# Second attention layer: heads in pairs, separate queries and keys, 64-row score matmuls

## The chip, the cores and the metric

The kernel runs on one core of one Trainium2 chip. The metric is the device time of one execution in microseconds (us). Three runs of the kernel before give 1429.86 as the median, 1425.5 to 1430.58. The engines are called TensorE (PE), VectorE (DVE), ScalarE (ACT), GpSimd (POOL) and SyncE (SP).

## What is computed

A small language-model tower on 4 x 512 tokens, width 128: an embedding, a causal attention layer, a merged feed-forward layer, a second attention layer without a mask, and a mixture of 64 experts, each behind a layer norm and added to the residual. The change lies in the second attention:

```
H, D = 8, 64                                  # heads, width of a head
q, k, v = x @ w_q, x @ w_k, x @ w_v           # x: normed residual, 512 tokens of 128 in each of 4 batches
s = (q / sqrt(D)) @ k.T                       # per batch and head, 512 x 512, no mask
e = exp(s - max(s));  p = e / sum(e)
y = concat_heads(p @ v) @ w_out + b_out
h = h + y
```

## The kernel before

Everything is kept transposed, 128 features on the partitions and 512 tokens of a batch on the free axis. Numbers are split into a high part (float32r, rounded) and a low part, and each product is three matmuls, high x high, high x low and low x high, in the helper `three` (L175 to L177).

Both attention layers are one sequence of 64 heads, NH = 64, of which heads 0 to 31 belong to layer 1 (width 128, causal) and heads 32 to 63 to layer 2 (width 64). Each engine has a function `step(n)` that writes its part of step n by hand; the engines run their own lists and meet only at semaphores. In layer 2 the weights of a head are combined first, in `heads` (L1190): w_q w_k^T into one 128 x 128 matrix, w_v w_out into another, at four places of layer 1 given by HEADS (L228). A head then goes through these pieces:

- `query` (L1336): combined matrix times x, three matmuls of 512 columns into bank 0; ScalarE copies the high part (L616), VectorE subtracts it for the low part (L1009).
- `scores(n, k)` (L1351): chunk k of 128 queries against x, three matmuls over 128 rows (L1363, L1364, L1367), into bank 1 or 2 in turn. VectorE takes the maximum (`top`, L1023), ScalarE the exponential with its sum (`exps`, L626). The next use of the bank waits for the exponential (`exp`).
- The reciprocal of the sums (L1036, three instructions a head) goes to GpSimd, which multiplies chunks 0 to 2 by it (`shares_of`, L406); VectorE multiplies chunk 3 (`last_product`, L1042).
- `turn(m, k)` (L1382): four transposes of 128 x 128 into bank 3 or 4; ScalarE copies the high part (`part`, L635), VectorE subtracts for the low part (L1030).
- `values` (L1401): x times the combined value matrices of two heads, six matmuls of 256 columns (ScalarE L612, VectorE L1004).
- `mix(r, k)` (L1386): three matmuls of 512 columns that add the head to the batch's sum in bank 6 or 7.

In step n TensorE works on the scores of head n, transposes head n-1 and mixes head n-2. Between these pieces each step has three places, "a", "b" and "c", at which `beside` puts side work by a table: the feed-forward layer of the batches that are through layer 1 (FFN), for batch b in steps 8(b+1)+2 to 8(b+1)+17, and the router of the batches that are through layer 2 (ROUTER). So steps 32 to 49 of layer 2 carry feed-forward work of batches 2 and 3, and steps 42 to 63 carry the router of batches 0 to 2. Weight modulation (`modulate`, L875, VectorE) is eight passes over 1029 columns in steps f = 6 to 8 of a batch. When VectorE has added the last head's sum (L1053), the router of the last batch and the experts follow.

## Time and profile before

| | us |
|---|---|
| median of three runs | 1429.86 |
| the profiled execution, its own time | 1433.83 |
| span of its trace | 1432.0 |
| TensorE busy (matmuls) | 1349.0 |
| VectorE busy | 1231.0 |
| ScalarE busy | 1004.8 |
| GpSimd busy | 625.2 |
| mean granted clock of TensorE | 0.973 |

The span divides by time: embedding and first norm up to about 47, layer 1's heads up to 332, layer 2's heads up to 685, the last batch's router and the experts after that. Busy time is an average over these parts; what the change does is read from the part of layer 2. Ends of matmuls are modelled and overlap the next matmul, so the spacing of starts tells more than a duration.

### The profile page before, as it was taken

The numbers are of one execution on the slowest core, as the hardware profiler recorded it, in microseconds if no ns is written. First come the engines' busy times: TensorE is split into PE (matmuls) and PEld (weight loads), VectorE is DVE, ScalarE is ACT, GpSimd is POOL, SyncE is SP. The second block draws the span as 40 slices with busy tenths as digits, with TensorE's granted clock in tenths as the row PEclk, the third lists the DMA queues.
The fourth block names the chain that finished last, engine by engine and source line by source line (L and its number), as shares of the span: only waits on it lengthen the run. The fifth ranks groups of instructions, "written<-read, shape, count | busy, mean of one in ns | idle before, by whom it ended". The sixth has DMA issues, their size and how long they took to land.

```text
span 1432.0 us, 20362 instructions
## 1 busy us (share of the span) xinstructions
PE 1349.0 (94%) x6598; PEld 1102.3 (77%) x6598; DVE 1231.0 (86%) x1936; ACT 1004.8 (70%) x1595; POOL 625.2 (44%) x684
## 2 busy tenths in 40 slices
PE   5899889898998999998699999999999999999998
PEld 4688777786876878787478888888888888888886
DVE  5688868778788788888589999999999999999998
ACT  6676565565766667676467777777777777777776
POOL 0334345344454434242324555455554555445540
PEclk9899989899999999999799999999999999999999
DMA  5200000000000000000123323333233332233231
GB/s 173 89 1 1 1 1 1 1 19 15 8 1 8 2 1 1 1 1 1 39 80 128 130 110 110 111 133 122 110 110 118 137 111 110 110 128 128 110 139 59
DMA packets 22716, 95.17 MB, mean 66 GB/s; under 512 B 3008, under 2 KB 4544, under 8 KB 14272
## 3 DMA queue, kind: packets, MB, share of 16 engines
q1 hardware_dynamic: 22656, 94.42, 18.2%
q8 instruction: 32, 0.52, 0.1%
q14 instruction: 28, 0.23, 0.1%
HBM read 92.83 MB, written 1.57 MB: 66 GB/s over the span
## 4 chain that ended last, share of the span: by engine, by line
PE 78%; DVE 14%; ACT 4%; issue 2%; DMA 1%; POOL 0%; SPq 0%; DVEq 0%; ACTq 0%
PE banks L175 21%; PE banks L176 21%; PE banks L177 21%; PE banks L1382 5%; DVE arena_f L875 3%; DVE arena_f32r L1030 2%; PE banks L1367 2%; PE banks L1364 2%; PE banks L1363 2%; DVE banks L1021 2%; DVE small L1023 1%; DVE arena_f32r L1004 1%; DVE arena_f32r L1009 1%; ACT arena_f32r L635 1%; DMA arena_f<-in_a 1%
## 5 line engine op out<-in xcount | busy, mean ns | idle before, releaser
L1104 DVE TENSOR_TENSOR arena_f<-arena_f 128x1024 f32<-128x1024 f32 x256 | 351.3, 1372 | 29.6 <-DMA arena_f<-comb 15.0
L1100 DVE TENSOR_TENSOR arena_f32r<-arena_f,arena_f32r 128x1024 fp32r<-128x1024 f32 x256 | 346.8, 1355 | 14.5 <-ACT arena_f32r L672 9.2
L696 ACT ACTIVATE arena_f<-banks,arena_f 128x1024 f32<-128x1024 f32 x252 | 282.4, 1120 | 81.5 <-PE banks L177 81.5
L672 ACT ACTIVATE arena_f32r<-arena_f 128x1024 fp32r<-128x1024 f32 x256 | 272.8, 1066 | 77.6 <-PE banks L177 76.2
L421 POOL TENSOR_TENSOR arena_f32r<-arena_f,constants 128x256 fp32r<-128x256 f32 x128 | 169.1, 1321 | 345.1 <-DMA arena_f<-in_ew 327.4
L175 PE MATMUL banks<-arena_f32r 128*128 128x512 f32 (+3 forms) x784 | 313.6, 400 | 1.2 <-DVE arena_f32r L1100 1.1
L406 POOL TENSOR_TENSOR arena_f<-arena_f,small 128x512 f32<-128x512 f32 (+2 forms) x192 | 176.7, 935 | 303.8 <-DVE small L1036 303.8
L177 PE MATMUL banks<-arena_f32r 128*128 128x512 f32 (+3 forms) x784 | 301.5, 385 | 0.0
L176 PE MATMUL banks<-arena_f32r 128*128 128x512 f32 (+3 forms) x784 | 301.5, 385 | 0.0
L175 PE MATMUL banks<-normed_hi,arena_f32r 128*128 128x512 f32 x596 | 246.0, 413 | 6.6 <-ACT arena_f L677 5.7
L177 PE MATMUL banks<-normed_hi,arena_f32r 128*128 128x512 f32 x596 | 239.2, 401 | 0.0
L176 PE MATMUL banks<-normed_lo,arena_f32r 128*128 128x512 f32 x596 | 239.0, 401 | 0.0
L626 ACT ACTIVATE arena_f<-banks,small 128x512 f32<-128x512 f32 (+3 forms) x256 | 155.4, 607 | 118.2 <-DVE small L1021 57.4
L1030 DVE TENSOR_TENSOR arena_f32r<-banks,arena_f32r 128x512 fp32r<-128x512 f32 (+3 forms) x256 | 150.6, 589 | 51.2 <-ACT arena_f32r L635 46.2
L424 POOL TENSOR_TENSOR arena_f32r<-arena_f,arena_f32r 128x256 fp32r<-128x256 f32 x128 | 189.3, 1479 | 10.0
L635 ACT ACTIVATE arena_f32r<-banks 128x512 fp32r<-128x512 f32 (+3 forms) x256 | 131.9, 515 | 77.3 <-PE banks L1382 76.1
L175 PEld LDWEIGHTS banks<-arena_f32r 128*128 128x128 f32 x784 | 149.9, 191 | 35.5 <-issue 3.4
L176 PEld LDWEIGHTS banks<-arena_f32r 128*128 128x128 f32 x784 | 149.4, 191 | 31.4 <-issue 3.6
L177 PEld LDWEIGHTS banks<-arena_f32r 128*128 128x128 f32 x784 | 148.7, 190 | 28.9
L1382 PE MATMUL banks<-constants,arena_f 128*128 128x128 f32 x832 | 139.0, 282 | 33.2 <-DVE arena_f32r L1030 28.5
L1382 PEld LDWEIGHTS banks<-constants,arena_f 128*128 128x128 f32 x832 | 105.3, 144 | 65.2 <-issue 34.2
L175 PEld LDWEIGHTS banks<-normed_hi,arena_f32r 128*128 128x128 f32 x596 | 114.1, 191 | 30.5 <-ACT arena_f L677 6.5
(183 smaller groups left out, 1834.2 us busy)
## 6 DMA issues: line engine op xcount, KB each, us to landing
arena_f<-comb SPq DMA_DIRECT2D x63, 1024.0 KB, 4.8
arena_f<-in_ew SPq DMA_DIRECT2D x64, 257.0 KB, 2.7
arena_f<-in_ffn SPq DMA_DIRECT2D x1, 4630.5 KB, 14.0
arena_f<-in_a SPq DMA_DIRECT2D x1, 2048.0 KB, 11.7
arena_f<-in_tok SPq DMA_DIRECT2D x1, 1024.0 KB, 4.9
arena_f<-in_a SPq DMA_DIRECT2D x4, 256.0 KB, 7.4
out<-residual SPq DMA_DIRECT2D x2, 512.0 KB, 2.7
comb<-arena_f SPq DMA_DIRECT2D x1, 512.0 KB, 4.2
```

The lines of the kernel that those rows point to most:

```text
L175: pe.matmul(o, w_hi, x_hi, start=start, stop=False, **kw)
L176: pe.matmul(o, w_hi, x_lo, start=False, stop=False, **kw)
L177: return pe.matmul(o, w_lo, x_hi, start=False, stop=stop, **kw)
L406: P.tensor_tensor(PB[i][:, k, 0:w], PB[i][:, k, 0:w], RDEN[:, 4 * i + k:4 * i + k + 1].to_broadcast([128, w]), ALU.mult)\
L421: P.tensor_tensor(WHI[i][:, c], WRAW[i][:, c], ONE.to_broadcast([128, 256]), ALU.mult)\
L424: P.tensor_tensor(WLO[i][:, c], WRAW[i][:, c], WHI[i][:, c].bitcast(F32), ALU.subtract)\
L672: A(HHI[k % 2], HG[k % 4], ACT.Copy).then_inc(s["hh"], 1)
L696: g = A(HG[k % 4], bank(4 + 2 * (k % 2), 2), ACT.Gelu, bias=WRAW[i][:, 512 + k // 2:513 + k // 2])
L1030: V.tensor_tensor(PTLO[k][:, lo:512], bank(3 + k % 2)[:, lo:512], PTHI[k][:, lo:512].bitcast(F32), ALU.subtract).then_inc(s["pt_lo"], 1)
L1100: V.tensor_tensor(HLO[k % 2], HG[k % 4], HHI[k % 2].bitcast(F32), ALU.subtract).then_inc(s["hl"], 1)
L1104: V.tensor_tensor(HG[k % 4], HG[k % 4], CB[i][:, 1024 * (k % 2):1024 * (k % 2) + 1024], ALU.mult)\
L1382: ins = pe.transpose(bank(3 + k % 2)[:, 128 * c:128 * (c + 1)], PB[m % 2][:, ORDER[l].index(c), 128 * j:128 * (j + 1)], ident)
```

## The change

Layer 2 no longer combines w_q and w_k. SyncE loads both (`WQK`, two DMAs more at the start and two later), `heads` on ScalarE and VectorE only splits them into high and low parts, and TensorE makes two weight matmuls per pair of heads instead of four. `query` of an even n now makes the 64-row keys of two heads (128 rows together), of an odd n their queries.

Heads n and n+1 go together through steps n and n+1. `pair_scores(n, u)` takes one chunk of 128 queries and makes both heads' scores, head n on rows 0 to 63 and head n+1 on rows 64 to 127, into banks 1 and 2: six matmuls over 64 rows, the two heads in turn. An even step takes query chunks 0 and 1 of both heads, an odd step chunks 2 and 3. So a pair is transposed two steps later and mixed three steps later (`turned_head`, `mixed_head`), the tail has one step more, and the shares live in twelve slots for three steps (`shares_at`, `place_of`). GpSimd multiplies all four chunks of a layer-2 step; VectorE's last product is gone there, and there are two reciprocals of two columns each. `step` runs for layer 1 only, with a second query at its end; `pair_step` runs for layer 2. The router's normalisation moves one step later, its last transposes to (7, "c") and (8, "a"), and the place of head pair 3 from step 33 to 32. ScalarE waits once, ahead of step 32, for the weights of head pair 2. SyncE's first expert weights wait for the last modulation instead of head pair 3, and some buffers move.

```diff
 def shares_of(n):
-    for k in range(3):
+    for k in range(3 + l):
-        pool.wait_ge(s["rden"], 3 * n + max(k, 1))
+        pool.wait_ge(s["rden"], reciprocals_before(n) + (max(k, 1) if l == 0 else 1 + k // 2))
...
 def query(n):
-    l, h, c = layer(n), n % H, chunk(n)
+    l, c = layer(n), chunk(n)
+    h = n % H if l == 0 else (n + 1 - 2 * (n % 2)) % H
...
+    if n > B * H and n % 2:
+        pe.wait_ge(s["q_lo"], n)
+    elif n > B * H:
+        pe.wait_ge(s["u_lo"], n - 2)
...
+def pair_scores(n, u):
+    j = 2 * (n % 2) + u
+    qs = slice(128 * j, 128 * (j + 1))
+    if n % 2 == 0 and u == 0:
+        pe.wait_ge(s["q_hi"], n + 2)
+    for t, (q, k) in enumerate(((QHI[1], QHI[0]), (QHI[1], QLO[0]), (QLO[1], QHI[0]))):
+        if n % 2 == 0 and u == 0 and t:
+            pe.wait_ge(s["q_lo"], n + t)
+        for i in range(2):
+            rows = slice(64 * i, 64 * (i + 1))
+            if t == 0:
+                pe.wait_ge(s["exp"], 4 * n + 2 * u + i - 1)
+            ins = pe.matmul(bank(1 + i), q[rows, qs], k[rows, :], start=t == 0, stop=t == 2)
+            if t == 2:
+                ins.then_inc(s["s_mm"], 1)
...
 def turn(m, k):
+    elif k == 0 and m % 2 == 0:
+        pe.wait_ge(s["p_pool"], products_before(m + 1) + 3)
     elif k == 0:
-        pe.wait_ge(s["p_pool"], 3 * m + 3)
-    if k == (3 if l == 0 else 0):
+        pe.wait_ge(s["p_pool"], products_before(m) + 4)
+    if (l, k) == (0, 3):
         pe.wait_ge(s["p_done"], m + 1)
```

The new order of TensorE, the conditions at both ends of the layer left out (m is the head that is turned, r the one that is mixed):

```
even n: pair_scores(n, 0); mix(r, 0); turn(m, 0); mix(r, 1); turn(m, 1); values(n - 2)
        pair_scores(n, 1); beside(n, "a"); mix(r, 2); turn(m, 2); values(n - 1)
        beside(n, "b"); mix(r, 3); turn(m, 3); beside(n, "c")
odd n:  pair_scores(n, 0); mix(r, 0); turn(m, 0); mix(r, 1); turn(m, 1)
        pair_scores(n, 1); query(n + 1); beside(n, "a"); mix(r, 2); turn(m, 2)
        beside(n, "b"); query(n + 2); mix(r, 3); turn(m, 3); beside(n, "c")
```

The order of the engines changes at every step of layer 2. On TensorE a step begins with two chunks of scores, of one head before (rows L1363 to L1367, each over 128 rows), followed by the first mixing and the first transposes. Before:

```order
L1363 MATMUL banks<-normed_hi,arena_f32r 128x512 [waits exp,q_hi]
L1364 MATMUL banks<-normed_lo,arena_f32r 128x512
L1367 MATMUL banks<-normed_hi,arena_f32r 128x512 [waits q_lo]
L1363 MATMUL banks<-normed_hi,arena_f32r 128x512 [waits exp]
L1364 MATMUL banks<-normed_lo,arena_f32r 128x512
L1367 MATMUL banks<-normed_hi,arena_f32r 128x512
L175 MATMUL banks<-arena_f32r 128x512 [waits pt_lo]
L176 MATMUL banks<-arena_f32r 128x512
L177 MATMUL banks<-arena_f32r 128x512
L1382 MATMUL banks<-constants,arena_f 128x128 [waits pt_lo,p_done,p_pool]
```

The same place in an even step now, with L1530 the 64-row score matmul of `pair_scores`, L176 to L178 the mixing and L1550 the transposes:

```order
L1530 MATMUL banks<-arena_f32r 128x512 [waits exp,q_hi]
L1530 MATMUL banks<-arena_f32r 128x512 [waits exp]
L1530 MATMUL banks<-arena_f32r 128x512 [waits q_lo]
L1530 MATMUL banks<-arena_f32r 128x512
L1530 MATMUL banks<-arena_f32r 128x512 [waits q_lo]
L1530 MATMUL banks<-arena_f32r 128x512
L176 MATMUL banks<-arena_f32r 128x512 [waits pt_lo]
L177 MATMUL banks<-arena_f32r 128x512
L178 MATMUL banks<-arena_f32r 128x512
L1550 MATMUL banks<-constants,arena_f 128x128 [waits pt_lo,p_pool]
```

Six matmuls stand where six stood, but they are one chunk of two heads instead of two chunks of one; the wait for VectorE's last product (`p_done`) is gone.

On VectorE a step of layer 2 before, from a head's first maximum (L1023) to its last, with subtractions of transposed shares (L1030), reciprocals (L1036) and the query's low part (L1009):

```order
L1023 TENSOR_REDUCE small<-banks 128x1 [waits s_mm]
L1030 TENSOR_TENSOR arena_f32r<-banks,arena_f32r 128x512 [waits pt_hi]
L1023 TENSOR_REDUCE small<-banks 128x1 [waits s_mm]
L1030 TENSOR_TENSOR arena_f32r<-banks,arena_f32r 128x512 [waits pt_hi]
L1036 RECIPROCAL small<-small 128x2 [waits exp]
L1030 TENSOR_TENSOR arena_f32r<-banks,arena_f32r 128x512 [waits pt_hi]
L1009 TENSOR_TENSOR arena_f32r<-banks,arena_f32r 128x512 [waits q_hi]
L1023 TENSOR_REDUCE small<-banks 128x1 [waits s_mm]
L1030 TENSOR_TENSOR arena_f32r<-banks,arena_f32r 128x512 [waits pt_hi]
L1036 RECIPROCAL small<-small 128x1 [waits exp]
L1023 TENSOR_REDUCE small<-banks 128x1 [waits s_mm]
```

An even step now, with L1099 the maximum, L1106 the subtraction of transposed shares, L1115 the reciprocal and L1084 the values' low part (x2 marks two in a row):

```order
L1099 TENSOR_REDUCE small<-banks 128x1 [waits s_mm] x2
L1106 TENSOR_TENSOR arena_f32r<-banks,arena_f32r 128x512 [waits pt_hi] x2
L1115 RECIPROCAL small<-small 128x2 [waits p_pool,exp]
L1106 TENSOR_TENSOR arena_f32r<-banks,arena_f32r 128x512 [waits pt_hi]
L1084 TENSOR_TENSOR arena_f32r<-banks,arena_f32r 128x512 [waits u_hi]
L1099 TENSOR_REDUCE small<-banks 128x1 [waits s_mm] x2
L1106 TENSOR_TENSOR arena_f32r<-banks,arena_f32r 128x512 [waits pt_hi]
L1115 RECIPROCAL small<-small 128x2 [waits p_pool,exp]
L1084 TENSOR_TENSOR arena_f32r<-banks,arena_f32r 128x512 [waits u_hi]
```

The maxima moved together in twos, and no subtraction of transposed shares stands between the two any more.

On ScalarE in layer 2 before, exponentials (L626) and copies of transposed shares (L635) alternate, with a query (L616) and values (L612):

```order
L626 ACTIVATE arena_f,small<-banks,small 128x512 [waits nmax]
L635 ACTIVATE arena_f32r<-banks 128x512 [waits av,pt_mm]
L626 ACTIVATE arena_f,small<-banks,small 128x512 [waits nmax]
L635 ACTIVATE arena_f32r<-banks 128x512 [waits av,pt_mm]
L616 ACTIVATE arena_f32r<-banks 128x512 [waits q_mm]
L635 ACTIVATE arena_f32r<-banks 128x512 [waits av,pt_mm]
L626 ACTIVATE arena_f,small<-banks,small 128x512 [waits nmax]
L612 ACTIVATE arena_f32r<-banks 128x512 [waits av,u_mm]
```

An even step now, with L657 the exponential, L666 the copy and L647 the values:

```order
L657 ACTIVATE arena_f,small<-banks,small 128x512 [waits nmax] x2
L666 ACTIVATE arena_f32r<-banks 128x512 [waits av,pt_mm] x2
L647 ACTIVATE arena_f32r<-banks 128x512 [waits av,u_mm]
L657 ACTIVATE arena_f,small<-banks,small 128x512 [waits nmax] x2
L666 ACTIVATE arena_f32r<-banks 128x512 [waits av,pt_mm]
L647 ACTIVATE arena_f32r<-banks 128x512 [waits av,u_mm]
L666 ACTIVATE arena_f32r<-banks 128x512 [waits av,pt_mm]
```

The exponentials moved together in twos ahead of the copies, and the third copy moved behind the second two of them, where it had stood ahead.

## Rows read from the trace of the kernel before

**Rows 1.** The page, chain that ended last, shares of the span by engine.

```profile
PE 78%; DVE 14%; ACT 4%; issue 2%; DMA 1%; POOL 0%; SPq 0%; DVEq 0%; ACTq 0%
```

**Rows 2.** Windows: length; busy PE, PEld, DVE, ACT, POOL; granted clock; DMA share, GB/s.

```profile
332.00:345.00 13.00, 8.57 (x50) 7.05 (x50) 12.15 (x21) 6.35 (x16) 6.65 (x16) 0.98 0.00 1
345.00:352.00 7.00, 6.64 (x23) 5.76 (x24) 6.00 (x9) 3.91 (x10) 2.04 (x2) 0.54 0.00 0
...
366.40:422.40 56.00, 55.97 (x315) 46.72 (x314) 44.04 (x85) 38.33 (x84) 27.16 (x45) 1.00 0.00 1
422.40:446.50 24.10, 19.16 (x104) 14.81 (x102) 22.66 (x39) 12.59 (x28) 11.62 (x20) 1.00 0.02 5
...
537.60:675.10 137.50, 132.55 (x750) 109.69 (x747) 118.61 (x297) 96.00 (x229) 52.31 (x70) 1.00 0.00 1
...
566.10:574.80 8.70, 8.70 (x51) 7.32 (x50) 7.27 (x16) 6.44 (x15) 3.88 (x5) 1.00 0.01 2
```

**Rows 3.** Timeline, TensorE in a step of layer 2: start, duration, instruction.

```profile
548.42 0.39 PE L1364 MATMUL banks<-normed_lo,arena_f32r 128*128 128x512 f32 x1
548.66 0.40 PE L1367 MATMUL banks<-normed_hi,arena_f32r 128*128 128x512 f32 x1
...
550.73 0.60 PE L1382 MATMUL banks<-constants,arena_f 128*128 128x128 f32 x4
551.08 0.48 PE L175 MATMUL banks<-normed_hi,arena_f32r 128*128 128x512 f32 x1
...
554.77 0.28 PE L175 MATMUL banks<-arena_f32r,normed_hi 128*128 128x256 f32 x1
554.89 0.28 PE L176 MATMUL banks<-arena_f32r,normed_hi 128*128 128x256 f32 x1
```

**Rows 4.** Timeline, TensorE around the 64-row weight matmuls of `heads`.

```profile
352.18 0.29 PE L176 MATMUL banks<-arena_f32r,normed_hi 128*128 128x256 f32 x1
352.31 0.27 PE L177 MATMUL banks<-arena_f32r,normed_lo 128*128 128x256 f32 x1
352.51 0.48 PE L1201 MATMUL banks<-arena_f 64*128 64x128 f32 x2
```

**Rows 5.** Timeline, VectorE and ScalarE in the step of rows 3.

```profile
548.39 0.69 DVE L1023 TENSOR_REDUCE small<-banks 128x1 f32<-128x512 f32 x1
...
549.00 0.68 DVE L1030 TENSOR_TENSOR arena_f32r<-banks,arena_f32r 128x512 fp32r<-128x512 f32 x1
549.12 0.69 ACT L626 ACTIVATE arena_f<-banks,small 128x512 f32<-128x512 f32 x1 [0.83 <-DVE small L1023]
...
550.23 0.60 ACT L635 ACTIVATE arena_f32r<-banks 128x512 fp32r<-128x512 f32 x1 [0.33 <-PE banks L1382]
...
550.72 0.68 ACT L626 ACTIVATE arena_f<-banks,small 128x512 f32<-128x512 f32 x1
...
550.86 0.69 DVE L1030 TENSOR_TENSOR arena_f32r<-banks,arena_f32r 128x512 fp32r<-128x512 f32 x1 [0.57 <-ACT arena_f32r L635]
...
551.38 0.60 ACT L635 ACTIVATE arena_f32r<-banks 128x512 fp32r<-128x512 f32 x1
```

**Rows 6.** Groups by line, 330 to 600: count, busy us, mean ns, idle before.

```profile
L406 POOL TENSOR_TENSOR arena_f<-arena_f,small 128x512 f32<-128x512 f32 x72 | 73.9, 1042 | 115.6 <-DVE small L1036 115.6
```

**Rows 7.** Chain in order of time, layer 2: start, length, what.

```profile
358.31 0.60 DVE small L1023
...
418.42 1.20 DVE arena_f L875
...
671.84 0.79 DVE arena_f L930 x4
```

**Rows 8.** Timeline: layer 2's first maximum, a second softmax, the last head sum.

```profile
332.01 0.68 DVE L1023 TENSOR_REDUCE small<-banks 128x1 f32<-128x512 f32 x1
...
667.34 1.43 ACT L553 ACTIVATE arena_f<-arena_f,small 128x64 f32<-128x64 f32 x4
...
684.81 0.69 DVE L1053 TENSOR_TENSOR residual<-banks,residual 128x512 f32<-128x512 f32 x1 [1.88 <-PE banks L177]
```

More of the change, by code:

```diff
@@ L646, in step @@
+            def step(n):
+                exps(n, 0)
+                if n >= 1:
+                    part(n - 1, 0)
+                exps(n, 1)
+                if n >= 1:
+                    part(n - 1, 1)
+                query(n + 1)
                 beside(n, "a")
-                if second:
-                    part(2)
-                if first:
-                    exps(2)
+                if n >= 1:
+                    part(n - 1, 2)
+                exps(n, 2)
                 beside(n, "b")
-                if first:
-                    values(n)
-                    exps(3)
@@ L661, in _ @@
             query(0)
-            for n in range(NH + 1):
+            for n in range(B * H):
                 step(n)
+            act.wait_ge(s["side_read"], until("heads", 2))
+            for n in range(B * H, NH + 2):
+                pair_step(n)
             last = B - 1
@@ new lines, in part, with over @@
+            def part(m, k):
+                l = layer(m)
+                lo = first_query(l, ORDER[l][k])
+                dve.wait_ge(s["pt_hi"], 4 * m + k + 1)
+                V.tensor_tensor(PTLO[k][:, lo:512], bank(3 + k % 2)[:, lo:512],
+                                PTHI[k][:, lo:512].bitcast(F32), ALU.subtract).then_inc(s["pt_lo"], 1)
+            def over(n, lo, hi):
+                i = n % 2
+                dve.wait_ge(s["exp"], 4 * n + hi)
+                if n >= B * H + 2:
+                    dve.wait_ge(s["p_pool"], products_before(n - 2) + hi)
+                V.reciprocal(RDEN[:, 4 * i + lo:4 * i + hi], DEN[:, 4 * i + lo:4 * i + hi]).then_inc(s["rden"], 1)
@@ L1056, in step @@
-                if second:
+                    add_heads(batch(n) - 1)
+                top(n, 1)
+                if n >= 1:
                     part(n - 1, 0)
-                if first:
-                    over(0, 2)
-                if second:
+                over(n, 0, 2)
+                if n >= 1:
                     part(n - 1, 1)
-                if n + 1 < NH:
-                    query(n + 1)
-                if first:
-                    top(2)
+                query(n + 1)
+                top(n, 2)
```

420 lines of the change are left out of this document (291 added, 129 removed).

## The prediction

> **What bounds the kernel now.** I read the chain of waits first, then the busy time by window, then the timeline of single steps. The chain says TensorE 78%, VectorE 14%, ScalarE 4% [rows 1]: TensorE is the bound, but not everywhere. The change touches only the second layer's heads, so its stretch is what counts: from the first score maximum of that layer at 332.01 to the last addition of a head sum at 684.81 [rows 8], 352.8 us. The experts' stretch after it is the same code, and so is the first layer.
>
> Inside the stretch the windows show two regimes [rows 2]. From 366.4 to 422.4 and from 537.6 to 675.1 TensorE is busy 100% and 96% of the time: it sets the time, and a step without side work takes 8.70 us with TensorE busy for all of it. From 422.4 to 446.5, where VectorE also builds the modulated weights, VectorE is busy 22.66 of 24.10 us and TensorE 19.16: VectorE sets the time. A change that takes work from TensorE therefore pays only down to the point where VectorE, or the hand-over between VectorE and ScalarE, ends last.
>
> **TensorE, part by part.** A full 512-column matmul is followed by the next after 0.23 us (548.42 to 548.66), four transposes take 0.35 (550.73 to 551.08), and 256-column matmuls, each with its own weight load, follow one another after 0.12 [rows 3]. Per head the kernel issues 12 score matmuls, 12 mixing, 3 query, 6 value matmuls (256 columns) and 16 transposes: 27 x 0.23 + 6 x 0.12 + 4 x 0.35 = 8.3, and about 0.1 for each first matmul after a change of type makes 8.6 to 8.7, which is the clean step. After, the 12 score matmuls of a step have 64 rows each, two heads' in turn. No row shows two matmuls on different rows of the array. Bounds: wholly side by side, six cost 3 x 0.23 = 0.70; one after the other, 6 x 0.233 = 1.40. I take 0.73, six starts 0.12 apart, since the nearest rows with a weight load for each short matmul are spaced so. A step then loses 2.77 - 1.46 = 1.3 us of TensorE time.
>
> Against this stands the change of the array's shape. The 64-row matmuls that exist today start 0.20 after a matmul whose neighbours are 0.12 to 0.13 apart [rows 4], so entering costs 0.08; leaving is taken the same. Two score blocks per step make four changes, 0.3 to 0.4 us, and a clean step of TensorE comes to 7.7. The Trainium skill, "TensorEngine Tiling (Array Packing)", Key Properties, states that changing the tiling mode drains TensorE, which speaks against many small blocks. If a drain were the 0.17 by which a matmul outlasts its spacing (0.40 against 0.23) [rows 3], four would cost 0.7 and a step 8.0; the row shows half of that, and either way the steps below hide it except where TensorE is full, some eight steps, 2 to 3 us.
>
> **VectorE and ScalarE, walked through.** From the timeline [rows 5]: a VectorE pass over 512 columns lets the next start after 0.61; an exponential starts 0.73 after the maximum it needs began; an exponential holds ScalarE for 0.66, a copy for 0.49; a VectorE subtraction starts 0.63 after the copy that feeds it. VectorE has 10 such passes in a step (4 maxima, 4 subtractions of transposed shares, 2 of queries or values) and loses the last product (about half a us) and one of three reciprocals: 6.2 us after, against 6.8. But the order is new. Both engines now do two heads' maxima, then two exponentials, and only then the copy that VectorE's next subtraction needs.
>
> Even step, VectorE's first maximum at 0: second 0.6; subtraction left over from the head before 1.2 to 1.8; exponentials 0.73 and 1.39; copy 2.05 to 2.65; so VectorE waits 0.88 and subtracts at 2.68; reciprocal, subtraction, values, done at 4.56; maxima 4.56 and 5.16, done 5.76; exponentials 5.29 and 5.95, copy 6.61 to 7.21; VectorE waits 1.48; subtraction 7.24, reciprocal, values, end 8.52. The scores of the next step are ready by then (last exponential read at 6.7, plus 1.1). Odd step: the same first half; then a query's subtraction fills part of the second wait, leaving 0.88; the second query closes a loop (matmuls wait for the first query's low part, then copy, low part, score matmuls) that delays the next maximum by another 0.75: 8.71. A pair costs **17.23**, 8.6 a head, although TensorE needs only 7.7. That is no better than today's 8.70 clean step. The gain is in steps where TensorE carries side work, since the matmuls beside the heads now fit into its slack.
>
> **GpSimd** takes four products of 1.04 each [rows 6] instead of three; it is busy 3.88 us of a clean step now [rows 2], so some 5 of 8.6: nothing waits. Without that cover the first transpose of an even step would wait for product three. The new waits (reciprocals for products two steps back, ScalarE for the weights of head pair 2) are met long before. The extra DMAs for queries and keys are small and early: nothing. The four weight-combining matmuls per pair that become two save under 0.3 us in all.
>
> **The sum**, against the 352.8 us of today:
> Steps 32 and 33: 26.3 now (332.0 to 358.3) [rows 7]. After: 1.2 for the second query ahead, then VectorE work of 9.4 and 7.9 (three and two weight modulations at 1.20 [rows 7] and fewer subtractions, as no transposed shares exist in step 33) with waits of 1.1 and 1.9: 21.5.
> Steps 34 to 49: 8 pairs x 17.23 = 137.8. Added: normalisation passes on VectorE at places without a wait, twelve of 0.6, 7; weight modulations of the last batch beyond the waits, 7.6; hidden-layer activations that stand ahead of the exponentials on ScalarE, two passes of 0.6 each time, of which 0.8 to 1.4 with the wait for their matmuls shows in each of four steps, 4.6; the 12 matmuls of "down" (2.8) ahead of the next scores, twice, 4.7; one step of dropping (replacing takes 0.79 in each of three places [rows 7], finding about half a us more, an estimate) with the second softmax's exponentials, 1.43 in a row [rows 8], in front, 4.3; smaller ones, 3. Total 169, against 179.3.
> Steps 50 to 63: 7 pairs x 17.23 = 120.6, and twice (router passes 1.6, preparation 0.4, dropping with softmax 3.4, shares 0.6) = 12: 132.6, against 137.5.
> Tail: one more step of transposes and mixing, because a pair is turned two steps later: 4 x (3 x 0.23 + 0.35 + 0.1) = 4.6, on 9.7 today (675.1 to 684.8): 14.3.
> Clock: after 13 us with TensorE busy for two thirds, the window 345 to 352 shows a granted clock of 0.54 [rows 2], its lower level, 1.2 instead of 2.4 GHz; 7 x 0.46 = 3.2 us lost. TensorE idles more now, so I add 4 for one or two more such falls.
> 21.5 + 169 + 132.6 + 14.3 + 4 = 341.4: **11 us less**. The profiled execution took 1433.83 (span 1432.0), 4 above the median of 1429.86; the difference is applied to the median: **1418**.
>
> **The rivals.** (1) The halves don't overlap, so the change does not do what it says. A block costs 1.40 instead of 0.73. For it: no row shows overlap. Against: the halves share neither rows nor output bank. In a pair the odd step's second exponential waits 0.7 longer and the others 0.4 together: 1.1 x 16 = 18, and where TensorE is full 0.8 x 8 = 6 more: 1442, **slower**. It decides from a start-to-start of about 0.17. The Trainium skill, "TensorE: Matmul & The Clock Gate", Part 3, states that matmuls in distinct row groups run concurrently, which is the forecast's side; no row here shows it. (2) The order eats the gain: VectorE waits behind two exponentials and a copy three times a pair in full and once in part, and any side work on ScalarE lengthens that. If a pair takes 18.0 instead of 17.23, 15 pairs give 11.5 back: 1430, no change. For it: in the steps where VectorE sets the time today, 1.44 of 24.10 us are still lost to waits [rows 2]. (3) The clock falls in every step that VectorE stretches: at 3.2 each, six more make 1437. For it the 0.54 window; against it, the stretch 422.4 to 446.5 kept 1.00 with TensorE busy 80%. (4) The waits close up, since copies may be ready earlier than walked, and steps come near TensorE's 7.7 plus side work: 15 us more gain, 1403.
>
> **How the numbers follow.** Forecast 0.42 (own range 1408 to 1428; 0.37 of it faster, 0.05 same); rival 1 0.15, slower; rival 2 0.18, same; rival 3 0.12 (0.08 slower, 0.04 same); rival 4 0.13, faster. That gives faster 0.50, same 0.27, slower 0.23, where 0.5%, about 7 us, is what a measurement of this kernel can tell from no change. The range takes in rivals 1 to 4 at their prices: 1402 to 1444.
>
> **What the profile after would show.** Score matmuls of 64 rows in starts about 0.12 apart (0.23 would be rival 1). A clean pair of steps of 17 to 17.5 us with TensorE busy under 95% and VectorE waiting for ScalarE's copies where today ScalarE waits for transposes. No products on VectorE in layer 2 and none of GpSimd's waited for. A stretch of about 342 from first maximum to last head sum, with the gain before 540 rather than after. The prediction is wrong if a clean step falls below 8.2 or stays above 9.0, or if the granted clock in the stretch drops below 0.93.

## The result, and the profile after

| | us | runs |
|---|---|---|
| kernel before, median (lowest to highest) | 1425.5 (1424.29 to 1430.58) | 7 |
| changed kernel, median (lowest to highest) | 1436.12 (1434.62 to 1440.4) | 7 |
| ratio, 95% interval | 1.0070 (1.0051 to 1.0089) | |
| profiled execution, before: time, span | 1433.83, 1432.0 | 1 |
| profiled execution, after: time, span | 1435.13, 1433.4 | 1 |

The changed kernel is **slower by 0.7%, 10 us**; 1418 was forecast. Beside each experiment stands its ratio to the kernel before, measured on the same chip; 0.001 is 1.4 us. The profiled execution of before is 8 us above that kernel's median, so differences between two single traces are read to a few us only.

Some of what lies between the two traces comes ahead of the change. The same pass of VectorE in the first layer (it takes up the gates of batch 2's feed-forward layer), in the traces of before and of after; timeline, start, duration, instruction:

```profile
320.08 0.16 DVE L867 TENSOR_TENSOR small<-banks,arena_f 128x8 f32<-128x8 f32 x1
```

```profile
314.02 0.16 DVE L947 TENSOR_TENSOR small<-banks,arena_f 128x8 f32<-128x8 f32 x1
```

The kernel before is 6.1 us behind there, with a granted clock of 0.95 since 60 us, where after had 0.98. From this pass to the last head sum before takes 364.7 us and after 372.7: these 8.0 are the loss as the traces show it, 2.3 ahead of the second layer's first maximum and 5.7 behind it.

The chain of work that ended last, shares of the span by engine (beside [rows 1]), has less TensorE and more ScalarE:

```profile
PE 74%; DVE 15%; ACT 7%; issue 3%; POOL 0%; DMA 0%; DVEq 0%; ACTq 0%
```

The layer's stretch begins and ends at other times, as in [rows 8]; timeline, start, duration, instruction:

```profile
328.24 1.29 DVE L1099 TENSOR_REDUCE small<-banks 128x1 f32<-128x512 f32 x2 [0.98 <-PE banks L1530]
...
686.72 0.69 DVE L1130 TENSOR_TENSOR residual<-banks,residual 128x512 f32<-128x512 f32 x1 [1.44 <-PE banks L178]
```

That is 358.5 us instead of 352.8; from there to the end both spans have about the same length (746.7 and 747.2). Windows (columns as in [rows 2]): from the first maximum of steps 32, 34 and 50, from 671.30 to the last head sum (the tail), and the whole stretch with the last addition; then two stretches of the same kind of before, steps 34 to 49 and the whole:

```profile
328.24:355.49 27.25, 19.89 (x78) 13.51 (x79) 20.17 (x29) 10.65 (x27) 11.66 (x16) 0.69 0.00 1
355.49:538.17 182.68, 167.13 (x922) 121.71 (x920) 138.43 (x281) 117.97 (x267) 100.27 (x150) 0.96 0.02 7
538.17:671.30 133.13, 126.81 (x734) 91.64 (x735) 106.03 (x258) 91.47 (x225) 65.99 (x84) 0.99 0.00 1
671.30:686.72 15.42, 14.75 (x81) 11.82 (x79) 9.39 (x25) 6.89 (x12) 0.20 (x1) 0.89 0.00 0
328.24:687.41 359.17, 328.57 (x1811) 238.67 (x1811) 274.70 (x588) 226.98 (x530) 178.74 (x250) 0.95 0.01 4
```

```profile
358.23:539.31 181.08, 171.70 (x935) 140.60 (x934) 148.29 (x313) 118.93 (x267) 83.68 (x135) 0.98 0.01 4
332.01:685.50 353.49, 331.49 (x1811) 272.28 (x1811) 293.49 (x653) 230.28 (x530) 145.82 (x224) 0.98 0.01 4
```

VectorE lost 18.8 us of work (293.5 to 274.7) and its idle time grew by 24.5 (60.0 to 84.5). Where that went stands in its waits: us in total, times, longest, in the stretch of after, then of before.

```profile
DVE arena_f32r L1106 <- ACT arena_f32r L666: 59.9, 64, 2.9
DVE small L1099 <- PE banks L1530: 11.6, 16, 1.3
```

```profile
DVE arena_f32r L1030 <- ACT arena_f32r L635: 36.2, 69, 1.9
DVE small L1023 <- PE banks L1367: 3.9, 9, 1.0
```

The first line is VectorE's subtraction of transposed shares waiting for ScalarE's copy, 23.7 us more; the second is a maximum waiting for scores, 16 times 0.7. Four of these lie in steps 32 and 33; in steps 50 to 63 six of the seven even steps begin with 0.59 of it, which is the loop of the second query (0.75 in the walk).

TensorE around a block of six 64-row matmuls, beside [rows 3, 4]:

```profile
541.09 0.28 PE L177 MATMUL banks<-arena_f32r,normed_hi 128*128 128x256 f32 x1
541.21 0.28 PE L178 MATMUL banks<-arena_f32r,normed_lo 128*128 128x256 f32 x1
541.41 0.97 PE L1530 MATMUL banks<-arena_f32r 64*128 64x512 f32 x6
542.32 0.50 PE L176 MATMUL banks<-arena_f32r 128*128 128x512 f32 x1
542.65 0.40 PE L177 MATMUL banks<-arena_f32r 128*128 128x512 f32 x1
```

Six take 0.97 with the 0.40 of the last, so starts are 0.115 apart: the halves do overlap. But the matmul after 541.21 was due at 541.33, the first mixing matmul starts at 542.32, and its successor 0.33 instead of 0.23 later: 0.99 + 0.10 = 1.09 for the block, where the prediction had 0.73 + 0.16 = 0.89.

VectorE in an even step, 556.12 to 565.81, with ScalarE's part of the first half behind it (beside [rows 5]):

```profile
556.12 1.29 DVE L1099 TENSOR_REDUCE small<-banks 128x1 f32<-128x512 f32 x2 [0.59 <-PE banks L1530]
557.33 0.68 DVE L1106 TENSOR_TENSOR arena_f32r<-banks,arena_f32r 128x512 fp32r<-128x512 f32 x1
558.82 0.69 DVE L1106 TENSOR_TENSOR arena_f32r<-banks,arena_f32r 128x512 fp32r<-128x512 f32 x1 [0.81 <-ACT arena_f32r L666]
...
560.70 1.28 DVE L1099 TENSOR_REDUCE small<-banks 128x1 f32<-128x512 f32 x2
563.39 0.69 DVE L1106 TENSOR_TENSOR arena_f32r<-banks,arena_f32r 128x512 fp32r<-128x512 f32 x1 [1.41 <-ACT arena_f32r L666]
...
564.07 0.14 DVE L920 TENSOR_SCALAR small<-banks 128x4 f32<-128x4 f32 x1
564.24 1.05 DVE L923 TENSOR_SCALAR small<-small 128x4 int32<-128x4 int32 x1
565.21 0.68 DVE L1084 TENSOR_TENSOR arena_f32r<-banks,arena_f32r 128x512 fp32r<-128x512 f32 x1
```

```profile
556.85 0.69 ACT L657 ACTIVATE arena_f<-banks,small 128x512 f32<-128x512 f32 x1 [1.31 <-DVE small L1099]
...
557.53 0.68 ACT L657 ACTIVATE arena_f<-banks,small 128x512 f32<-128x512 f32 x1
...
558.19 1.17 ACT L666 ACTIVATE arena_f32r<-banks 128x512 fp32r<-128x512 f32 x2
```

Maximum, two exponentials, then the copy, 2.07 us after the maximum: the walk had 2.05. The waits of 0.81 and 1.41 are the walked 0.88 and 1.48. The side work (0.14 + 1.05) stands behind the wait, not in it, and the step is 9.69 instead of the 8.54 of an even step without any: all of it adds.

Step lengths, first maximum to first maximum by the two timelines:

| step | 32 | 33 | 36 | 39 | 44 | 47 | 50 | 51 | 52 | 53 |
|---|---|---|---|---|---|---|---|---|---|---|
| before | 12.02 | 14.20 | 11.94 | 12.40 | 11.97 | 12.23 | 9.08 | 9.67 | 9.24 | 8.94 |
| after | 15.09 | 12.16 | 12.64 | 13.71 | 12.09 | 12.31 | 8.54 | 9.41 | 9.69 | 9.40 |

No kind of step became shorter by what the forecast needed, and the tail is a loss by itself. The place in after that corresponds to 675.1 in before is 672.01, where two subtractions follow the last dropping pass (675.03 in before); from there the tail is 14.7 instead of 9.8.

### The profile page after: what moved, and what is told of

The parts are those of the page before. It is cut to its first block, busy times and chain, and to the rows that moved or that the text cites. A ratio compares the mean times of both kernels' runs of the same rounds, so it can differ in the third digit from the quotient of the medians.

```text
span 1433.4 us, 20356 instructions
## 1 busy us (share of the span) xinstructions
PE 1342.0 (94%) x6582; PEld 1065.1 (74%) x6582; DVE 1215.3 (85%) x1876; ACT 1001.6 (70%) x1599; POOL 667.9 (47%) x716
## 4 chain that ended last, share of the span: by engine, by line
PE 74%; DVE 15%; ACT 7%; issue 3%; POOL 0%; DMA 0%; DVEq 0%; ACTq 0%
PE banks L176 21%; PE banks L177 20%; PE banks L178 20%; PE banks L1550 4%; PE banks L1530 3%; DVE arena_f L955 2%; ACT arena_f L657 2%; DVE arena_f32r L1106 2%; DVE banks L1097 2%; DVE small L1099 2%; ACT arena_f32r L666 1%; DVE arena_f32r L1084 1%; DVE arena_f32r L1089 1%; ACT arena_f32r L651 1%; PE banks L1514 1%
## 5 line engine op out<-in xcount | busy, mean ns | idle before, releaser
L440 POOL TENSOR_TENSOR arena_f<-arena_f,small 128x512 f32<-128x512 f32 (+2 forms) x224 | 210.7, 959 | 289.6 <-DVE small L1115 289.5
L455 POOL TENSOR_TENSOR arena_f32r<-arena_f,constants 128x256 fp32r<-128x256 f32 x128 | 175.0, 1367 | 340.2 <-DMA arena_f<-in_ew 310.3
L176 PE MATMUL banks<-arena_f32r 128*128 128x512 f32 (+3 forms) x784 | 317.4, 405 | 1.9 <-DVE arena_f32r L1241 1.1
L178 PE MATMUL banks<-arena_f32r 128*128 128x512 f32 (+3 forms) x784 | 303.7, 387 | 0.0
L176 PE MATMUL banks<-normed_hi,arena_f32r 128*128 128x512 f32 x596 | 245.6, 412 | 11.1 <-ACT arena_f L755 5.7
L657 ACT ACTIVATE arena_f<-banks,small 128x512 f32<-128x512 f32 (+3 forms) x256 | 154.3, 606 | 135.8 <-DVE small L1099 74.1
L178 PE MATMUL banks<-normed_hi,arena_f32r 128*128 128x512 f32 x596 | 237.4, 398 | 0.0
L1106 DVE TENSOR_TENSOR arena_f32r<-banks,arena_f32r 128x512 fp32r<-128x512 f32 (+3 forms) x256 | 149.9, 587 | 70.1 <-ACT arena_f32r L666 66.4
L176 PEld LDWEIGHTS banks<-arena_f32r 128*128 128x128 f32 x784 | 150.2, 192 | 48.4 <-issue 14.2
L178 PEld LDWEIGHTS banks<-arena_f32r 128*128 128x128 f32 x784 | 149.8, 191 | 29.2
L1550 PE MATMUL banks<-constants,arena_f 128*128 128x128 f32 x832 | 141.9, 286 | 28.7 <-DVE arena_f32r L1106 26.5
L666 ACT ACTIVATE arena_f32r<-banks 128x512 fp32r<-128x512 f32 (+3 forms) x256 | 131.3, 516 | 52.2 <-PE banks L1550 51.5
L1550 PEld LDWEIGHTS banks<-constants,arena_f 128*128 128x128 f32 x832 | 106.2, 146 | 66.8 <-issue 28.3
L176 PEld LDWEIGHTS banks<-normed_hi,arena_f32r 128*128 128x128 f32 x596 | 112.9, 189 | 44.3 <-issue 7.7
```

What stands on the lines that cost most here:

```text
L176: pe.matmul(o, w_hi, x_hi, start=start, stop=False, **kw)
L178: return pe.matmul(o, w_lo, x_hi, start=False, stop=stop, **kw)
L440: P.tensor_tensor(shares_at(n, k)[:, 0:w], shares_at(n, k)[:, 0:w], RDEN[:, 4 * i + k:4 * i + k + 1].to_broadcast([128, w]), ALU.mult)\
L657: A(shares_at(n, k)[:, 0:w], bank(SBANK[k])[:, 0:w], ACT.Exp, bias=NMAX[:, 4 * i + k:4 * i + k + 1], scale=-1.0 if l == 0 else 1.0, accum_ ...
L1106: V.tensor_tensor(PTLO[k][:, lo:512], bank(3 + k % 2)[:, lo:512], PTHI[k][:, lo:512].bitcast(F32), ALU.subtract).then_inc(s["pt_lo"], 1)
L1550: ins = pe.transpose(bank(3 + k % 2)[:, 128 * c:128 * (c + 1)], of[:, 128 * j:128 * (j + 1)], ident)
```

## The experiments

Theory A: VectorE and ScalarE, waiting for one another, set the step. Theory B: the extra falls of TensorE's clock made the loss. Theory C: TensorE's own work sets it.

**1. One copy of ScalarE in another place**, in both kinds of step:

```diff
                     if first:
                         exps(n, 2)
-                        exps(n, 3)
                     if m < NH:
                         part(m, 2)
+                    if first:
+                        exps(n, 3)
```

> ScalarE copies the third transposed share of a head between the two exponentials of a step's second half instead of after both. Theory A (ScalarE's order: VectorE waits for copies that stand behind two exponentials): VectorE's waits for copies fall from 59.9 to about 40 us and the time from 1436 to between 1416 and 1426. Theory B (the extra falls of TensorE's clock made the loss): the order hardly matters, 1433 to 1438, unless it shortens the pauses too. Theory C (TensorE's own work, with the changes of shape, sets the step): 1434 to 1438.

Measured: **0.9998 (0.9985 to 1.0010)**, 10 us less than the changed kernel. VectorE's wait for copies, as above:

```profile
DVE arena_f32r L1108 <- ACT arena_f32r L666: 44.2, 59, 2.3
DVE small L1101 <- PE banks L1532: 12.5, 17, 1.4
```

The wait shrank by 15.7 us and the stretch from 359.2 to 349.7. The time, 1430.0, lies above A's 1416 to 1426, but the kernel before took 1430.3 on this chip, and experiments 2 and 6, with the changed kernel's order, took 1440.0 and 1439.4 on it: 10 us less, the low end of what A expects. So the place of one copy per step is worth the whole loss. Measured again later beside other versions:

> The version with the third copy between the two exponentials of a step's second half, measured again on the same chip as the next three. If its gain was real: ratio to the kernel before 0.998 to 1.002, as at first. If the first measurement was a lucky chip: 1.004 to 1.007, like the versions built on it.

**0.9986 (0.9972 to 1.0001)**: it holds.

**2. The three matmuls of one head ahead of the other's** (the loops over products and heads change places).

> The three matmuls of one head are issued before the three of the other head, so that neighbours lie on the same 64 rows. If neighbours on the two halves run side by side (a block of six in 0.98 us), the block should now take about 1.6, 64 blocks x 0.6 = 38 us of TensorE time. Theory C (TensorE sets the step): 25 to 38 us more, 1461 to 1474. Theory A (ScalarE and VectorE set it): only the later second maximum shows, 10 to 20 more, 1446 to 1456. If six matmuls don't overlap in the kernel as it is either: no change, 1436.

Measured: 1.0082 (1.0055 to 1.0110), the changed kernel's time within 2 us, because the block is no longer:

```profile
546.36 0.97 PE L1530 MATMUL banks<-arena_f32r 64*128 64x512 f32 x6
```

Either the halves overlap in this order too, or a 64-row matmul is short wherever it lies. The next run tells.

**3. All six on the same 64 rows.**

```diff
-ins = pe.matmul(bank(1 + i), q[rows, qs], k[rows, :], start=t == 0, stop=t == 2)
+ins = pe.matmul(bank(1 + i), q[0:64, qs], k[0:64, :], start=t == 0, stop=t == 2)
```

> Both heads' score matmuls read the first 64 rows of their operands, so that all six of a block lie on one half of the array (the second head's scores are then the first head's over again: part of the computation is changed). Reading 1 (neighbours on different halves run side by side, and when three and three were issued the two halves still overlapped): six on one half can't overlap and the block takes about 1.4 to 1.6 instead of 0.98 us. Reading 2 (a 64-row matmul starts 0.12 after the one before it wherever that one lies): 0.98 again, and the halves have nothing to do with it.

Measured: 1467.97 us in one execution, and the block

```profile
511.79 1.66 PE L1529 MATMUL banks<-arena_f32r 64*128 64x512 f32 x6
```

1.66, starts 0.25 apart. The overlap is real, and it comes of lying on different halves; within a block it doesn't matter which head's matmuls are issued first.

**4. Full rows instead of halves** (`q[:, qs]` and `k`, 128 rows each).

> The score matmuls use all 128 rows, six of them per block in the same places (each then sums two heads' scores: part of the computation is changed, the order and the number of instructions are not). A block should take 6 x 0.233 = 1.40, without the change of shape, against the 0.98 and some 0.3 around it of the halves: 0.1 to 0.4 us more per block, 64 blocks. Theory C (TensorE sets the step): 6 to 26 us more, 1442 to 1462. Theory A (VectorE waiting for ScalarE sets it): 0 to 6 more. If changing the shape costs more than the halves save: faster than 1436.

Measured: 1.0101 (1.0068 to 1.0134), some 4 us more than the changed kernel. The two intervals overlap, so the 4 could be nothing; the traces' stretches, 363.5 and 358.5, say 5. The block takes 1.40, to the start of what follows:

```profile
500.88 1.56 PE L1529 MATMUL banks<-arena_f32r 128*128 128x512 f32 x6
502.28 1.00 PE L1408 MATMUL banks<-arena_f,normed 128*128 128x64 f32 x8
```

So the halves, the core of the change, save 0.3 us in each of 64 blocks (1.09 against 1.40), 19 us of TensorE's time, and some 4 us of the kernel's. The pair order without them is 14 us slower than the kernel before.

**5. Less of TensorE's work**: the middle product of the three left out.

> The changed kernel with two of the three products of each score, the query's high part by the key's low part left out (part of the computation is left out): four matmuls a block instead of six, 64 x 0.23 = 15 us less of TensorE's work. Theory C (TensorE sets the steps): 10 to 15 us less, ratio 0.997 to 1.000. Theory A (the chain over VectorE and ScalarE sets them): 0 to 4 less, 1.004 to 1.007. Both at once (the chain in clean steps, TensorE in those with side work): 5 to 9 less.

Measured: 1.0025 (1.0005 to 1.0045), 6 us less, with some 4 either way. That is the expectation's third case, both at once: 15 us less work on TensorE gives about 6, 19 more costs about 4.

**6. TensorE's pauses filled.**

```diff
+for _ in range(k):
+    pe.matmul(y_bank(b), ZW[:, :], bchunk(XHI, c), start=False, stop=False, skip_group_check=True)
```

> Matmuls with zero weights, added to the open sum of the heads, stand ahead of ten of TensorE's waits of 0.6 to 2.9 us in the second layer's stretch, so many as fit into each wait at 0.23 us (63 in all); nothing else changes. Theory B (the extra falls of the clock made the loss): of eight falls in the stretch at most three are left, and 5 to 10 us come back, 1426 to 1431. Theory A (VectorE and ScalarE set the step): the clock rises and the time stays, 1433 to 1440. If the pauses move instead of being filled: up to 10 more.

Measured: 1.0064 (1.0042 to 1.0085), the changed kernel's time. Windows around the same fall, of the changed kernel, then of this one (its stages lie 7 us later), and its whole stretch:

```profile
428.00:432.00 4.00, 4.00 (x18) 2.72 (x17) 3.90 (x7) 2.39 (x6) 3.19 (x8) 0.61 0.00 0
```

```profile
432.00:436.00 4.00, 3.75 (x21) 2.87 (x20) 3.34 (x4) 1.82 (x5) 3.59 (x8) 1.00 0.00 0
436.00:440.00 4.00, 4.00 (x31) 3.28 (x30) 3.85 (x7) 2.53 (x7) 3.17 (x8) 1.00 0.02 4
331.88:694.25 362.37, 337.13 (x1874) 244.53 (x1874) 273.88 (x588) 226.66 (x530) 178.93 (x249) 0.97 0.01 4
```

The falls of the granted clock (to 0.50, the lower level) at 412, 428, 448, 518 and 596 are gone, one at 374 is new, and summed over windows of 2 us the missing share of the clock went from 19.7 to 13.1 us (8.5 in before). From the first head sum to the last the time went from 330.0 to 328.8 us only, and the fill in steps 32 to 34 cost 4.4. Those later falls are not the loss: B falls, for them. The long fall at 328 to 344 was not lifted by the fill. In the trace of full rows it was half as long (4.3 instead of 7.8 us of clock missing), and from the gate pass shown above to step 34 both took 41.5 us. Eleven traces in pair order (the changed kernel, experiments 1, 2, 4, 5 and 11 to 15, and the repeat of 1) have 5.9 to 15.0 us of clock missing in that part and take 39.4 to 43.4; before has 3.4 and takes 38.2. The versions differ in other things too, so this bounds the price of that fall and doesn't give it.

**7. The fourth product back on VectorE.**

```diff
-                for k in range(3 + l):
+                for k in range(3):
...
                         over(n, 2, 4)
+                        last_product(n)
```

> VectorE multiplies the fourth chunk of each head of the second layer again, GpSimd three. About 0.55 us more VectorE work in each of 32 steps, 17 us. Theory A (VectorE with its waits for ScalarE sets the step, and nothing of the fourth product is hidden): 12 to 17 more, 1448 to 1453. Theory C (TensorE sets it): 0 to 5 more, 1436 to 1441. If GpSimd's fourth product were itself waited for: faster than 1436.

Measured: 1.0365 (1.0327 to 1.0404), 42 us more, over twice the highest expectation. The group of the product (count, busy us, mean ns), here and in the stretch of before:

```profile
L1122 DVE TENSOR_SCALAR arena_f<-arena_f,small 128x512 f32<-128x512 f32 x32 | 43.7, 1366 | 1.1
```

```profile
L1042 DVE TENSOR_SCALAR arena_f<-arena_f,small 128x512 f32<-128x512 f32 x32 | 17.5, 548 | 1.1
```

1.37 us instead of 0.55, and 44 us of VectorE work came out as 42 us of time: hardly any of it is hidden in the pair order.

**8. GpSimd's fourth product alone, in the kernel before** (the first transpose of a head waits for it).

> The kernel before with one part of the change alone: in the second layer GpSimd multiplies the fourth chunk too, and the first transpose of a head waits for it. VectorE loses 32 x 0.55 = 17.5 us. Where VectorE sets the step (some ten steps) up to 5 us come back; but the fourth product is the last thing of a step, takes 1.04 instead of 0.55 us and is waited for by the next step's first transposes: where TensorE is full that costs some 0.5 to 1.0 us in each of some twenty steps. Slower by 5 to 15, 1430 to 1440, if the wait shows; faster by up to 5 if it is covered.

Measured: 1.0015 (0.9995 to 1.0035), no change. VectorE's work is less, but TensorE waits 9.6 us for the product, which it never did:

```profile
PE banks L1383 <- POOL arena_f L406: 9.6, 8, 3.1
```

**9. and 10. Side work taken out of both kernels.**

```diff
-V.scalar_tensor_tensor(WM, TV[:, 1 + e, :], ...
+w = slice(0, P0 if b < 2 else 1)
+V.scalar_tensor_tensor(WM[:, w], TV[:, 1 + e, w], ...
```

> The changed kernel with the sixteen weight modulations of the second layer's stretch cut to one column (part of the computation is left out: the weights of the last two batches are not modulated). They took 1.41 us each, so about 20 us of VectorE's side work is gone. If side work adds in full to the chain from VectorE to ScalarE and back (theory A): 14 to 20 us less than 1436, relative to the kernel before 0.993 to 0.997. If it lies in waits, as the prediction took for all but 7.6 us: 4 to 8 less.

> The same cut in the kernel before (part of the computation is left out in the same way): 16 modulations of 1.34 us. TensorE is full in most of these steps there and VectorE has slack, so theory A expects that a part only comes back, 6 to 10 us, ratio 0.993 to 0.996. If side work on VectorE costs the same in both kernels, the ratio falls as far as it does in the changed kernel, 14 us or more.

Measured: changed kernel 0.9971 (0.9950 to 0.9992), 14 us less than with the modulations; kernel before 0.9898 (0.9859 to 0.9938), 14.6 us less. The sixteen took 22.1 and 21.4 us (1.38 and 1.34 each, three of them ahead of the first maximum), and what is left of them takes 5.0 and 4.0, so VectorE has 17 us less work in either kernel and four fifths of that came out as time. Steps 34 to 49, with eight of them, went from 182.7 to 175.3 us, and from 181.1 to 173.8 in before. The first expectation was right; of the second, its alternative: before hides no more of them than after, though its TensorE was busy for 171.7 of those 181.1 us.

**11. to 13. Further order on top of experiment 1.** First copies between the exponentials of the first half too:

```diff
                         exps(n, 0)
+                    if m < NH:
+                        part(m, 0)
+                    if first:
                         exps(n, 1)
```

> Copies stand between the exponentials in the first half of a step too (first exponential, first copy, second exponential, second copy), not in the second half alone. Walked, the second copy of the half ends at the same time, so theory A expects the same as with the second half alone, 1429 within 3 us; if the first copy were what TensorE waits for, 3 to 6 us less; if the second exponential now releases its bank too late, 3 to 6 more.

Then, on that, `values(n - 2)` of VectorE behind `top(n, 2)` and `top(n, 3)`, `mix(r, 3)` of TensorE ahead of `values(n - 1)`, and `query(n + 1)` ahead of `pair_scores(n, 1)`:

> On top of copies between the exponentials in both halves: in even steps VectorE takes the maxima of the second half ahead of the first values' low part, and TensorE the last mixing ahead of the second values; in odd steps TensorE computes the first query ahead of the second half's scores. By theory A each takes something out of the chain from VectorE to ScalarE and back, some 0.3 to 0.6 us per step: 1415 to 1425, faster than both kernels. By theory C (TensorE full): no more than 2 to 4 us off the version with copies between alone, 1426 to 1430. If the second query's loop sets the odd steps: 1428 to 1434.

Then, on experiment 1 alone, `query(n + 2)` ahead of `beside(n, "b")` on all three engines, and `finish` of the last two batches after the next step's `top(n, 1)`:

> The version with the third copy between the exponentials, and two places mended: in odd steps the second query (its matmuls, ScalarE's copy and VectorE's low part) stands ahead of the side work of the step's middle, since ScalarE's weight copy held it up for 2.44 and 2.00 us in that version's trace; and VectorE takes up the result of the feed-forward layer after the next step's first two maxima, where it waited 2.51 and 1.90 us for it. If the chain from VectorE to ScalarE and back with the second query's loop sets the time (theory A), 4 to 8 us less than that version, 1422 to 1426 where it had 1430. If TensorE is full by then (theory C), 0 to 2 less.

Measured: 1.0040 (1.0019 to 1.0060), 1.0037 (1.0015 to 1.0059), 1.0069 (1.0047 to 1.0090): each gave away 6 to 10 us of what experiment 1 had gained, and none reached the time that theory A gave it. In experiment 12 VectorE's wait for copies was 24.9 us, and that for scores had risen to 22.3:

```profile
DVE arena_f32r L1113 <- ACT arena_f32r L666: 24.9, 42, 2.2
DVE small L1106 <- PE banks L1537: 22.3, 45, 1.5
```

The wait moved from ScalarE to TensorE: in that version an even step without side work takes 8.52 us with TensorE at work for 8.24 of it (two blocks 2.06, four mixings 3.16, four turns 1.40, two values 1.62, by its timeline), so VectorE's chain of 8.54 and TensorE's work lie 0.3 apart, and an order that shortens one by lengthening the other gives nothing. Why experiment 13 lost most isn't settled. A part of it can be the moved `finish`, which experiment 15 has too: VectorE's wait for scores is 20.4 us in the one and 19.5 in the other, 12.5 in experiment 1. No run here takes the second query's place apart from it.

**14. and 15. Only the two waits that the trace of experiment 1 names.** ScalarE's `high_weights` of the last two batches behind `query(n + 2)`; then `finish` moved as well.

> That version with one more edit: for the last two batches ScalarE's copy of the modulated weights stands behind the copy of the second query instead of ahead of it (two places in the stretch, where TensorE waited 2.44 and 2.00 us for that query). Theory A: 3 to 4.4 us less than that version. If the wait only moves to the weights (VectorE's low part of them and the first hidden matmuls come later): 0 to 1 less.

> The version before this one, and VectorE takes up the feed-forward result of the last two batches after the next step's first two maxima, where it waited 2.51 and 1.90 us for TensorE. Theory A: another 2 to 4 us less, 1421 to 1425, ratio 0.994 to 0.997. If TensorE, which computes that result just then, sets those steps: 0 to 1 less.

Measured: **0.9979 (0.9960 to 0.9998)** and 1.0007 (0.9986 to 1.0028). TensorE's wait for that query, in experiment 1 and with the weights later:

```profile
PE banks L1532 <- ACT arena_f32r L651: 5.8, 4, 2.4
```

```profile
PE banks L1535 <- ACT arena_f32r L651: 1.4, 2, 0.7
```

4.4 us of the wait gone, 1 us of the time by the ratios, which is within the noise. This is the fastest version: 13 us below the changed kernel, 3 below the kernel before, with an interval that ends just under 1; as the best of many versions it may owe some of the 3 to luck. Moving `finish` gave that back: VectorE's wait for scores rose from 12.8 to 19.5 us.

## Why the prediction was wrong

The sum against the traces, in us (the marks of before are the ones that correspond to those of after: 539.31 for step 50 instead of the 537.6 that the prediction took, and 675.03 for the tail):

| part | before | forecast | after |
|---|---|---|---|
| steps 32 and 33 | 26.2 | 21.5 | 27.25 |
| steps 34 to 49 | 181.1 | 169 | 182.7 |
| steps 50 to 63 | 135.7 | 132.6 | 133.8 |
| tail | 9.8 | 14.3 | 14.7 |
| more falls of the clock | | 4 | in the parts above |
| together | 352.8 | 341.4 | 358.5 |

**Right: the overlap** (rival 1 falls by experiment 3). Also right: **the walk of a clean step**. Even step 8.54 us, forecast 8.52; odd step 53 is 9.40 with a normalisation pass of 0.67 in it, so 8.73, forecast 8.71. Steps 50 to 63 and the tail came within 1.2 and 0.4 us.

**Wrong: TensorE's clean step of 7.7.** The term that failed is the change of shape: 0.36 per block around 0.73 instead of 0.16, so 0.4 us more per step, 8.1; the timeline of experiment 12 gives 8.24. Entering a block cost the forecast 0.08 (541.33 to 541.41); leaving it, "taken the same", cost the other 0.28. In sum the 0.17 per change that the prediction weighed and set aside was nearer. The Trainium skill, "TensorEngine Tiling (Array Packing)", Key Properties, states that changing the tiling mode drains TensorE; the late start behind the block agrees. This term alone didn't lose the gain, since the chain from VectorE to ScalarE and back was longer still.

**Wrong: the side work, and with it the sum.** Steps 32 to 49 account for 19.5 of the miss of 17.1, with the 4 us set apart for the clock in them. The step that failed is the sentence that the gain lies "in steps where TensorE carries side work, since the matmuls beside the heads now fit into its slack". TensorE's new slack isn't slack to use: the step is now the chain from VectorE to ScalarE and back, at 8.54 to 8.73 as long as TensorE's 8.70 had been, and side work on VectorE adds to it.

In steps 34 to 49 side work was priced at 31 us over eight clean pairs and showed as 45. Of the 31, at most 22 were VectorE's own passes (7, 7.6, 4.3 and 3) and 9 waits for other engines. VectorE was busy 138.4 us there, some 39 more than 16 clean steps need, and waited 44.3, 5 more than the 39 that the walked waits come to. So side work didn't fill the waits, since in VectorE's queue it mostly stands behind them, and 39 us of it stood where 22 were priced. The modulations were not the term that was off: 7.6 for eight, 7.4 by experiment 9, whose expectation sets the 7.6 against all sixteen and leaves out the five priced in full in steps 32 and 33. Off were passes that have no term of their own beside "smaller ones, 3": the low part of the weights (L960, 3.7), the small passes of the norms (4.3), the head sums (1.4), and the feed-forward result, taken up and added:

```profile
L971 DVE TENSOR_TENSOR residual<-residual,normed 128x512 f32<-128x512 f32 x2 | 2.4, 1222 | 0.0
L965 DVE SCALAR_TENSOR_TENSOR normed<-banks,arena_f,normed 128x512 f32<-128x512 f32 x2 | 1.5, 751 | 4.0 <-PE banks L178 4.0
```

Experiment 10 says that these steps were misread in the kernel before already: with TensorE busy 95% of the time, VectorE's side work cost as much there as it does now. A high busy share did not mean that TensorE set their time.

In steps 32 and 33 VectorE worked 20.2 us and waited 7.1, where the prediction had 17.3 of work, 3.0 of waits and 1.2 for the second query. How much of that is the long fall of the clock is open.

**Rival 2's outcome came**, worse than priced: the order ate the gain and 10 us more. But its condition did not hold, since a clean pair took 17.27 and not 18.0; the loss is in the steps with side work, ahead of the first maximum and in the tail. Experiment 1 shows that the order matters, since one copy's place gives 10 us back, and experiment 4 that the halves give some 4 on top of an order that costs 14. **Rival 3** was right that the clock falls more often (eight falls instead of four in the stretch) and wrong about the price: experiment 6 removed five of them and won nothing. That its 1437 lies next to the measured 1436 is chance. **Rival 4** falls.

None of the signs of being wrong that the prediction named came up: a clean step stayed between 8.2 and 9.0, and the clock in the stretch was 0.95. They looked at clean steps, and the miss lay in the others.

**GpSimd**: right that nothing waits (one wait of 1.9 at the last pair). But the product was taken as half a us saved per step; alone it brought nothing (experiment 8), and in the pair order it is what keeps the change from costing 50 (experiment 7).

What stays open is why the two queries' order and the moved `finish` in experiment 13 cost 10 us more than experiment 1, and what the long fall of the clock at the layer's start costs.

## What to carry to other kernels

Before counting on an engine's new slack, walk the engines that feed it with the side work in the queue where it stands: a wait absorbs only what is queued ahead of the waiting instruction. List every pass of that side work; here a third of it had no term. When an order puts work of two items in a row, check what the next engine needs first; a copy behind two exponentials instead of one cost 10 us here, where the whole array packing brought some 4. When one bound is taken to within a few per cent of another, further edits to either shift the wait and not the time, so measure each alone.

## What the runs showed of the hardware

**VectorE's pass over data in SBUF stood still while GpSimd multiplied.** At 564.24 VectorE's 4-element pass takes 1.05 us, exactly as GpSimd's product begins (timeline of after):

```profile
564.23 2.04 POOL L440 TENSOR_TENSOR arena_f<-arena_f,small 128x512 f32<-128x512 f32 x2 [2.53 <-DVE small L1115]
```

The two products are one of 1.0 us after the other; VectorE goes on when the first is over. The same groups, after and before (count, busy us, mean ns): small pass, low part of the weights.

```profile
L923 DVE TENSOR_SCALAR small<-small 128x4 int32<-128x4 int32 x8 | 5.5, 688 | 0.3
L960 DVE TENSOR_TENSOR arena_f32r<-arena_f,arena_f32r 128x1024 fp32r<-128x1024 f32 x2 | 3.7, 1855 | 0.0
```

```profile
L843 DVE TENSOR_SCALAR small<-small 128x4 int32<-128x4 int32 x8 | 2.0, 249 | 0.3
L880 DVE TENSOR_TENSOR arena_f32r<-arena_f,arena_f32r 128x1024 fp32r<-128x1024 f32 x2 | 2.4, 1216 | 0.0
```

0.25 became 0.69 and 1.22 became 1.86, some 5 us in the stretch, and the product of experiment 7 went from 0.55 to 1.37. The Trainium skill, "SBUF — State Buffer", section "Who interferes with whom", states that a VectorE instruction with two inputs in SBUF, or in a two-port mode, which `tensor_scalar` can be in, contends with GpSimd for a shared pair of ports, and that in such a mode whoever issues first has the pair for its whole instruction while the other is blocked; the row at 564.24 agrees. In experiment 7 a product of VectorE began at 563.59, GpSimd's at 563.64, and VectorE's took 1.37 and GpSimd's 1.04, so the start times of a trace don't tell who comes first to within 0.05. Passes that read a bank of PSUM kept their 0.68 us (maxima and subtractions, before and after).

**The order within a block of half-row matmuls was free**: three and three on one half after the other took the same 0.97 us as alternating ones. The profile gives a block's matmuls in one row, so how the second half's get started early isn't seen.
